# The last chunk of a DLRM tower by quarters of its samples instead of by halves of its features

**Profile.** One profiled execution on the slowest core, in us unless ns is written; L12 is line 12 of the kernel. 1 busy time (PEld: TensorE's weight loads), 2 busy tenths in 40 slices (PEclk: granted clock), 3 DMA queues, 4 the chain that ended last, 5 costly groups with the idle time before them and its releaser, 6 DMA issues.

```text
span 105.8 us, 3691 instructions
## 1 busy us (share of the span) xinstructions
PE 97.3 (92%) x1554; PEld 86.3 (81%) x1554; DVE 74.7 (71%) x193; ACT 55.0 (52%) x150; POOL 67.0 (63%) x75
## 2 busy tenths in 40 slices
PE   3898999999999679999999999999992799999993
PEld 3765886888888579999988899899881699999991
DVE  2189999999999799981765786373189279471732
ACT  4053737965961960300794785331187489181631
POOL 2787777777777777777777777777777777000000
DMA  1899998994992159622222221222222222100000
GB/s 21 246 255 268 248 262 164 249 225 71 279 203 56 53 90 413 243 56 56 67 65 56 64 56 53 59 56 64 64 53 56 68 51 62 35 0 6 0 0 0
DMA packets 4872, 11.62 MB, mean 110 GB/s; under 512 B 2100, under 2 KB 2236, under 8 KB 4728
## 3 DMA queue, kind: packets, MB, share of 16 engines
q1 hardware_dynamic: 2680, 6.93, 22.8%
q0 software_dynamic: 2176, 4.46, 18.4%
HBM read 11.24 MB, written 0.00 MB: 106 GB/s over the span
## 4 chain that ended last, share of the span: by engine, by line
PE 70%; DVE 12%; DMA 5%; issue 4%; POOL 3%; ACT 3%; POOLq 1%; ACTq 0%
PE acc L502 14%; PE acc L455 13%; PE acc L592 12%; PE wide L547 6%; DVE onehot L743 6%; PE tp L515 6%; PE acc L630 5%; DVE low L760 5%; PE wide L582 4%; PE wide L566 3%; DMA rows<-in_tbl_dram,idx 3%; POOL rows L431 3%; DMA ids_int<-in_ids_picked_dram 2%; PE wide L445 2%; PE tp L592 2%
## 5 line engine op out<-in xcount | busy, mean ns | idle before, releaser
L431 POOL DMA_INDIRECT rows<-in_tbl_dram,idx x68 | 66.3, 974 | 21.7 <-issue 19.8
L455 PE MATMUL acc<-onehot,high 125*128 125x512 f32 x48 | 18.2, 400 | 0.5 <-DVE onehot L743 0.3
L455 PE MATMUL acc<-onehot,low 125*128 125x512 f32 x48 | 17.6, 393 | 0.1
L502 PE MATMUL acc<-onehot,high 125*128 125x256 f32 x64 | 16.7, 297 | 0.0
L743 DVE TENSOR_SCALAR onehot<-wanted,rownum 125x1024 fp32r<-125x1024 f32 x24 | 16.4, 750 | 0.0
L502 PE MATMUL acc<-onehot,low 125*128 125x256 f32 x64 | 15.7, 282 | 0.0
L899 ACT CAST high<-table 125x1024 fp32r<-125x1024 f32 x10 | 10.4, 1050 | 8.8 <-PE acc L455 7.4
L287 DVE COPY pairs<-wide 26x64 f32<-26x64 f32 x48 | 10.4, 216 | 5.9 <-PE wide L547 5.4
L592 PE MATMUL acc<-pairs,w_sb 128*128 128x128 f32 x112 | 14.0, 278 | 0.0
L515 PE MATMUL tp<-ident,rows 128*128 128x128 f32 x64 | 10.1, 277 | 3.5 <-DMA rows<-in_tbl_dram,idx 2.0
L592 PEld LDWEIGHTS acc<-pairs,w_sb 128*128 128x128 f32 x112 | 13.0, 192 | 0.1
(11 more groups left out here) (61 smaller groups left out, 109.0 us busy)
## 6 DMA issues: line engine op xcount, KB each, us to landing
table<-in_tbl_dram SPq DMA_DIRECT2D x10, 448.0 KB
rows<-in_tbl_dram,idx POOLq DMA_INDIRECT x68, 3.5
w_sb<-in_w_dram SPq DMA_DIRECT2D x1, 1024.0 KB, 5.3
table<-in_tbl_dram SPq DMA_DIRECT2D x10, 52.0 KB
w_sb<-in_w_dram SPq DMA_DIRECT2D x1, 512.0 KB, 6.5
pairs<-in_dense_dram SPq DMA_DIRECT2D x4, 8.0 KB
pairs<-stage SPq DMA_DIRECT2D x4, 8.0 KB
pairs<-stage SPq DMA_DIRECT2D x4, 10.5 KB
```

Source lines behind the costliest of these rows:

```text
L431: pool.indirect_dma_start(row(c, t), None, gathered[t - K], bass.IndirectOffsetOnAxis(ap=idx[:, c, t - K:t - K + 1].bitcast(U32), axis=0), ...
L455: return nc.tensor.matmul(acc[:, pick_bank(p, t), :], part[:, p % 2, t, k, :], onehot[:, (HOT[p] + k) % HOTBUFS, t, :], start=start, stop= ...
L502: last = nc.tensor.matmul(acc[:, pick_bank(p, t), cols], part[:, p % 2, t, k, :], onehot[:, (HOT[p] + k) % HOTBUFS, t, cols], start=(k == ...
```

**Timings so far.**

- median of 3 runs: 108.3 us (108.22 to 109.67)
- profiled execution, its own time: 107.65 us
- its span: 105.8 us
- PE (TensorE matmul) busy: 97.3 us, 92% of the span
- PEld (TensorE weight load) busy: 86.3 us, 81%
- DVE (VectorE) busy: 74.7 us, 71%
- ACT (ScalarE) busy: 55.0 us, 52%
- POOL (GpSimd) busy: 67.0 us, 63%
- 85 to 90 us: PE, DVE, ACT busy: 5.00, 4.57, 4.58 us
- 95 to 100 us: PE, DVE, ACT busy: 5.00, 2.33, 2.29 us
- granted TensorE clock, every stretch from 55 us: 1.00
- copies products to `pairs`, 26x64, DVE / ACT: 216 / 204 ns each

**Computes.**

```python
e = jnp.stack([tbl_0[ids[:, 0]], ..., tbl_26[ids[:, 26]]], axis=1)      # 512 x 27 x 128, f32
z = jnp.einsum('bnd,bmd->bnm', e, e)[:, i, j]                           # i, j = triu_indices(27, k=1): 351 pairs
h = jnp.concatenate([z, dense_ctx], axis=1)                             # 512 x 367
h = jnp.maximum(h @ W_top1 + b_top1, 0.0)                               # 512
h = jnp.maximum(h @ W_top2 + b_top2, 0.0)                               # 256
y = h @ W_top3                                                          # 512 x 1
```

**Modification.** The last chunk has a first gather of one feature alone (table 2), and then 16 gathers, four for each quarter of 32 samples. Each of the 16 fetches four features of the quarter at once, from tables that are joined in memory; VectorE adds the offsets to the indices. Each quarter is transposed, copied to `embT`, multiplied one sample in each matmul, and copied to `pairs`. The products of the low ten features of the second half are taken apart (`low_gram`). The last chunk's first layer is divided into the samples of three quarters and those of the last one. The second half of chunk 1's layer 2 stands behind all four parts of chunk 2's `gram`. ScalarE's order changes like VectorE's, which is shown. The old functions of the last chunk (`last_transposes`, `early_gram`, `late_gram`, `early_out`, `late_out` and what goes with them) are gone.

```diff
+        def quarter_row(q, f):
+
+            return rows[:, (LASTC * (F - K) + 1 + q * TGROUP + f) % ROWBUFS, :]
...
+        def quarter_out(copy, q, part):
+
+            b0 = LASTC * P + q * PART
+            a = K + 1 + part * HALF * TGROUP
+            return copy(embT[:, b0:b0 + PART, a:a + HALF * TGROUP],
+                        tp[:, part, 0:HALF, :].rearrange("d f (i m) -> d m (f i)", m=PART))
...
+        def later_out(copy, q, s):
+
+            b0 = q * PART + s * STRIP
+            for j in range(QUADS):
+                n = first_upper(j)
+                last = copy(pairs[QUAD * j:QUAD * j + kept_rows(j), LASTC, :, b0:b0 + STRIP],
+                            found_later(q)[QUAD * s:QUAD * s + kept_rows(j), :, n:n + 2 * TILES - 1:2]
+                            .rearrange("p g r -> p r g"))
             return last
...
+            pool.wait_ge(s_offset, 1)
+            for q in range(QUARTERS):
+                for f in range(TGROUP):
+                    m = 1 + q * TGROUP + f
+                    pool.wait_ge(s_tp, groups_before(LASTC * (F - K) + m - ROWBUFS))
+                    pool.indirect_dma_start(
+                        quarter_row(q, f), None, joined[f],
+                        bass.IndirectOffsetOnAxis(ap=idx[:, LASTC, m:m + 1].bitcast(U32), axis=0),
+                    ).then_inc(s_quarter[q][f // HALF], 16)
...
+            def quarter_transposes(q, part):
+
+
+                pe.wait_ge(s_quarter[q][part], 16 * HALF)
+                if q == 0:
+                    pe.wait_ge(s_emb[part], (ALONE_GROUP + 1) // 2)
+                else:
+                    pe.wait_ge(s_qemb[part], q)
+                for n in range(HALF):
+                    last = nc.tensor.transpose(tp[:, part, n, :], quarter_row(q, part * HALF + n), ident[:, :])
+                last.then_inc(s_qtp[part], 1)
...
+            def low_gram():
+
+                pe.wait_ge(s_emb[ALONE_GROUP % 2], (ALONE_GROUP + 1) // 2)
+                for g in range(PART // 2):
+                    for s in range(QUADS):
+                        b = LASTC * P + WHOLES * PART + s * (PART // 2) + g
+                        last = nc.tensor.matmul(found_low()[QUAD * s:QUAD * s + LOW, g, :],
+                                                embT[:, b:b + 1, 0:LOW].rearrange("d o t -> d (o t)"),
+                                                embT[:, b:b + 1, 1:LOW + 1].rearrange("d o t -> d (o t)"),
+                                                start=True, stop=True)
+                last.then_inc(s_lowgram, 1)
+
+            def quarter_gram(q):
+
+                for e in range(2):
+                    pe.wait_ge(s_qemb[e], q + 1)
+                    if q == 0:
+                        pe.wait_ge(s_pairs[e], REGIONS * STAGED + 1)
+                    if q == 2:
+                        pe.wait_ge(s_pairs[e], REGIONS * LASTC)
+                    if q == 3:
+                        pe.wait_ge(s_qpairs[e], 1)
+                for g in range(STRIP):
+                    for s in range(QUADS):
+                        b = LASTC * P + q * PART + s * STRIP + g
+                        place = found_first()[:, q] if q < WHOLES else found_later(q)
+                        last = nc.tensor.matmul(place[QUAD * s:QUAD * s + F - 1, g, :],
+                                                embT[:, b:b + 1, 0:F - 1].rearrange("d o t -> d (o t)"),
+                                                embT[:, b:b + 1, (1 if q < WHOLES else LOW + 1):F]
+                                                .rearrange("d o t -> d (o t)"), start=True, stop=True)
+                last.then_inc(s_qgram, 1)
...
+            def last_layer1(o, b0, b1):
+
+
+                if b0 == 0:
+                    bank_free(LASTC, o)
+                for r in range(TILES):
+                    last = nc.tensor.matmul(h1_bank(LASTC, o)[:, b0:b1], w1_sb[:, r, o * P:(o + 1) * P],
+                                            pairs[:, LASTC, r, b0:b1], start=(r == 0), stop=(r == TILES - 1))
+                if b1 == P:
+                    last.then_inc(s_h1, 1)
...
             transposes(14)
             layer2(1, (0, 1))
             gram(2, 0, 0)
-            layer2(1, (2, 3))
             gram(2, 0, 1)
             transposes(15)
             gram(2, 1, 0)
+            gram(2, 1, 1)
+            layer2(1, (2, 3))
+            quarter_transposes(0, 0)
+            quarter_transposes(0, 1)
             layer3(1)
-            gram(2, 1, 1)
-            transposes(16)
-            transposes(17)
-            early_gram(0)
-            early_gram(1)
-            early_gram(2)
-            layer1(2, h1_order(2)[0:2])
-            transposes(18)
-            layer1(2, h1_order(2)[2:4])
+            low_gram()
+            quarter_gram(0)
+            quarter_transposes(1, 0)
+            quarter_transposes(1, 1)
+            quarter_gram(1)
+            layer1(2, h1_order(2))
+            quarter_transposes(2, 0)
+            quarter_transposes(2, 1)
             layer2(2, (0, 1))
-            last_transposes()
+            quarter_gram(2)
             layer2(2, (2, 3))
-            late_gram(0)
-            late_gram(1)
+            quarter_transposes(3, 0)
+            quarter_transposes(3, 1)
             pe.wait_ge(s_moved[LASTC % 2], moved_count(LASTC))
             for e in range(2):
-                pe.wait_ge(s_pairs[e], REGIONS * LASTC + len(EARLY_PARTS))
-            for o in h1_order(LASTC):
-                bank_free(LASTC, o)
-                layer1_tiles(LASTC, o, range(TILES - LATE_TILES))
-            for n in range(LATE_TILES):
-                r = TILES - LATE_TILES + n
-                for e in range(2):
-                    pe.wait_ge(s_late[e], n + 1)
-                for o in h1_order(LASTC):
-                    layer1_tiles(LASTC, o, range(r, r + 1))
+                pe.wait_ge(s_qpairs[e], 2)
+            ready = (QUARTERS - 1) * PART
+            order = h1_order(LASTC)
+            last_layer1(order[0], 0, ready)
+            quarter_gram(QUARTERS - 1)
+            for o in order[1:]:
+                last_layer1(o, 0, ready)
+            layer3(2)
+            for e in range(2):
+                pe.wait_ge(s_qpairs[e], QUARTERS - 1)
+            for o in order:
+                last_layer1(o, ready, P)
             layer2(LASTC)
-            layer3(2)
             layer3(LASTC)
...
+            dve.wait_ge(s_ids, 16)
+            for f in range(TGROUP):
+                begins = 0
+                for i in range(1, TGROUP):
+                    begins += gathered[1 + f * TGROUP + i - 1].shape[0]
+                    part = idx[i * PART:(i + 1) * PART, LASTC, 1 + f:1 + PARTS:TGROUP]
+                    last = nc.vector.tensor_scalar(part, part, begins, None, ALU.add)
+            last.then_inc(s_offset, 1)
...
+            def quarter_transposed(q):
+                dve.wait_ge(s_qtp[0], q + 1)
+                quarter_out(nc.vector.tensor_copy, q, 0).then_inc(s_qemb[0], 1)
+
+            def low_staged():
+                dve.wait_ge(s_lowgram, 1)
+                dve.wait_ge(s_moved[LASTC % 2], moved_count(LASTC - 2))
+                for s in (0, 1):
+                    last = low_out(nc.vector.tensor_copy, s)
+                last.then_inc(s_lowout[0], 1)
+
+            def first_quarters():
+                dve.wait_ge(s_qgram, WHOLES)
+                for s in (0, 1):
+                    last = first_stage_out(nc.vector.tensor_copy, s)
+                last.then_inc(s_stage[0], 1)
+                for s in (0, 1):
+                    last = first_out(nc.vector.tensor_copy, s)
+                last.then_inc(s_qpairs[0], 1)
+
+            def later_quarter(q):
+                dve.wait_ge(s_qgram, q + 1)
+                for s in (0, 1):
+                    last = later_out(nc.vector.tensor_copy, q, s)
+                last.then_inc(s_qpairs[0], 1)
...
             h1_blocks(1, h1_order(1))
             transposed(14)
-            h2_block(1)
             gram_out(2, 0)
             staged(2, 1)
-            transposed(16)
+            h2_block(1)
+            quarter_transposed(0)
             y_row(1)
-            parted(2, 1)
-            early_stage(0)
-            early_columns(0)
-            early_stage(1)
-            early_stage(2)
-            early_columns(2)
-            h1_blocks(2, h1_order(2)[0:2])
-            transposed(18)
-            h1_blocks(2, h1_order(2)[2:4])
-            dve.wait_ge(s_tp, END + 1)
-            end_out(nc.vector.tensor_copy, 0).then_inc(s_embend[0], 1)
-            early_columns(1)
+            rest_out(2, 1)
+            low_staged()
+            quarter_transposed(1)
+            first_quarters()
+            h1_blocks(2, h1_order(2))
+            quarter_transposed(2)
+            later_quarter(2)
+            quarter_transposed(3)
             h2_block(2)
-            late_part()
+            later_quarter(3)
+            y_row(2)
             h1_blocks(LASTC, h1_order(LASTC))
             h2_block(LASTC)
```

(165 more changed lines are left out.)

72 lines of the change are left out of this document (9 added, 63 removed).

**Forecast.** The last gather's landing, about 91.9 us, and TensorE's tail behind it set the end: tail terms sum to 6.2 us, layer 2 starts 3.1 us earlier, 0.3 us is allowed for handovers, giving 105.5 us, between 104.4 and 107.0 us.

**After the run.** The edit cost 3.4% of the run time.

The changed kernel took 112.52 us (median of 5 runs, 112.25 to 116.39) where the kernel before took 109.16 us (108.22 to 110.29): a ratio of 1.034, interval 1.025 to 1.042. The ratio is taken over each kernel's fast executions alone, so it is not the quotient of these two medians. Each execution of the changed kernel had stretches in which TensorE's granted clock was 0.50 (1.2 instead of 2.4 GHz), by the mean clock 3.3 us at the least (0.985 over 110.4 us), and the profiled one, 116.39 us with a span of 114.6 us, had one more than the median, so its end is read at two clocks.

What follows compares the result with a forecast made beforehand.

Steps and rivals of the forecast that it cites:

- the tail behind the last gather's landing: TensorE's work from the last gather's landing to layer 2 of the last chunk: 6.2 us, layer 2 starting 3.1 us earlier.
- The price of layer 1's narrow pieces: Last chunk's divided layer 1: one block over 96 columns 0.67 us, by columns; 32 instructions over 32 columns 1.9 us.
- what could make it end slower: Divided layer 1 at 0.11 us an instruction takes back 2.5 us, delayed chunk 2 layers 1.5 us: about 109.2 us.
- The low products: Products of the low columns in the last chunk, added to its other products: about 1.4 us.
- The landing as the bound: Last gather lands near 91.9 us; before it, the removed products leave TensorE enough slack to arrive in time.
- all handovers ahead of it: More handovers per quarter before the last gather's landing: 0.3 us allowed.
- the products of the last two quarters: A quarter's products in the one-sample form on TensorE: 0.85 us in the tail.
- The copies of a quarter's products: 16 copies, eight per engine, about 1.4 us, covered by three more blocks of layer 1, 2.0 us.

**Why the prediction was wrong.**

The prediction was 105.5 us: about 3 us saved in the tail behind the last gather's landing. Measured were 112.5 us, 3.4% slower than before. The main cause is two costs of TensorE that the prediction had too small, each shown by leaving it out. With the last chunk's layer 1 undivided the kernel took 110.4 us; with the 64 matmuls of the low products and their copies left out it took 109.4 us; with both, 106.9 us, 0.973 of the kernel before (0.964 to 0.982). What is left without both is 2.7% faster than before, about the gain forecast for the whole; but the low products are work that the change needs, so this kernel shows what they cost and is no replacement.

**The price of layer 1's narrow pieces** is the step that failed at the end. The prediction took 0.083 us for an instruction over 96 columns, by columns, and an estimated 0.06 us over 32, by doubling the 0.030 us of a matmul with 64 weight columns: together 4.6 us. Measured were 0.112 us (16 instructions in 1.79 us) over 96 columns and 0.112 and 0.119 us (1.79 and 1.90 us) over 32: the full price of 128 columns. In the kernel without the low products, whose clock held through this part, the 64 instructions took 7.6 us, 3.0 us above the sum. Each instruction loads 128 weight columns, whatever number of columns it then works on, and the row of before (1.79 us for 16) could not tell the two apart, since both numbers were 128 there. The 0.030 us could not be doubled either: these matmuls wrote the two halves of the partitions in turn, and very likely two of them ran side by side, which no run isolated. The prediction had named this price among what could make it end slower: 2.5 us back, and 1.5 us from later handovers, about 109.2 us (109.5 us with the 0.3 us for handovers that its forecast has and this sum lacks). That lies within 2% of the kernel before; more than 2% slower had a chance of 0.06.

The Trainium skill's page "TensorE: Matmul & The Clock Gate", section "LDWEIGHTS (loading the stationary operand)", gives a weight load as the number of weight columns divided by 1.2, in ns, whatever the contraction: by estimate 107 ns for 128 columns. The trace agrees: runs of 16 instructions took 112 to 119 ns an instruction with 32, 96 and 128 moving columns alike.

**The low products** are the second mis-sized term. They were put at 1.4 us without a working; their 128 instructions at the 0.013 us of the products with 26 columns would be 1.6 us. Measured were 3.2 us from the first to the start of what follows. The matmuls themselves were not dear: within a burst 25 weight loads with ten columns took 0.30 us, 12 ns each. But between the bursts TensorE paused for 0.2 to 0.3 us at a time, with no semaphore to wait for, four of them 1.0 us together; the prediction had none. Behind them stood a gap of 1.37 us in the middle of quarter 0's products; without them that gap is gone.

**The landing as the bound** was the step that failed in the middle. The sum of the tail began at the last gather's landing, about 91.9 us by the prediction and about 91.2 us in the trace, on the ground that the removed products leave TensorE enough slack to arrive in time, with 0.3 us for all handovers ahead of it. There was no such slack. In the kernel before TensorE ran from 83.1 us to the last transposes at 92.1 us without waiting, and by the prediction's own figures the products ahead of them only fell from 3.9 us (the old form's 7.8 us less the 3.84 us of the late ones) to 3.8 us (three quarters at 0.81 us and the 1.4 us), while 0.9 us of chunk 2's layer 2 was moved ahead of them. In the changed kernel TensorE came to the last transposes at 97.7 us. It lost 2.5 us in two gaps, 1.8 us more than forecast in the low products, 0.6 us waiting for ScalarE's copy of quarter 1, and 1.9 us in chunk 2's layer 1 at half clock (5.46 instead of 3.57 us). Removing products only helps if the engine they are removed from reaches the point on time; the replacement has as many matmuls as the old form, 128, and 64 low ones more.

**The clock** is the part that the prediction did not weigh. Of the changed kernel no execution of six kept 1.00, and the profiled one fell to 0.50 at 86.1 us, behind a stretch of one-sample products of 10 and 26 columns. It is not the main cause: with about 2.5 us of matmuls added in the gaps two executions kept 1.00 and still took 111.5 and 111.7 us, about 4 us above those of before at the same clock. Against the median of 112.5 us this makes it worth about 1 us, an estimate. With layer 1 undivided, four executions at a mean clock of 1.00, 0.984, 0.969 and 0.954 took 108.6, 109.5, 111.3 and 112.5 us. What brings the fall was not isolated. The gaps alone do not: it came as well where they were filled, and where the order without them was put back, though TensorE stood still there too (busy 3.75 of the 5.60 us ahead of the fall). The low products alone do not either: without them it came near 79.6 us, and without them and with layer 1 undivided near 10 us, far ahead of the last chunk. And the kernel before kept 1.00 from 80 to 85 us with TensorE busy 2.44 of 5 us.

**The gaps** are waits that no semaphore ends: they stand inside a run of matmuls that began long before. Three findings point to the supply of TensorE's instructions. Filled with other work, about 1.1 us and 1.5 us at full clock, the gaps shrank to 0.38 us and to nothing, with the median unmoved. The trace's queue of instruction transfers, which moves packets of 16 KB, lands one at 76.95 us and one at 84.86 us, 1.42 and 1.43 us before the two gaps end. And the gaps keep their place in the program, not in time: in the changed kernel and in the five others that show it the first stands behind the same, 1099th, weight load of the trace, whatever was added, moved or left out around it, and ends 1.3 to 1.6 us behind the landing of such a packet; the second stands behind the 1353rd in both kernels that have it. That the wait is for these packets is argued from this, not shown by a run of its own; that the short pauses within the low products are of the same kind is not shown. The Trainium skill's page "Runtime: NRT & Kernel Launch", section "Instruction fetch mechanics", says that instructions are refilled in blocks of 16 KiB, 256 instructions, and that crossing a boundary is mostly hidden. The size agrees with the packets of the trace. If the gaps are such crossings, they were not hidden here, with 1.09 and 1.37 us.

**What was right**: the products of the last two quarters, in the one-sample form, take 0.65 to 0.7 us each at full clock (0.85 us forecast), against 3.84 us for the late products before. The gathers still end at the same time: the last is issued at 88.69 us instead of 88.57 us. The copies of a quarter's products take 1.6 us (1.4 us forecast).

**What to carry to other kernels.**

Before a matmul is divided along its moving columns, find out which of its two sizes sets its price: where a 128-column weight load comes with each piece, a piece of 32 columns costs as much as one of 128, and the division pays only if the waits it hides are longer than the second pass (here 2.3 us of waiting, 0.98 and 1.28 us, against 3.6 us). A rate read from matmuls that stand side by side on different output partitions is no rate for one that fills the array. A run of very thin matmuls is to be priced with its pauses, not by its columns alone. And before work is counted as slack ahead of a landing, look whether the engine waits for that landing at all.

**What the runs showed of the hardware.**

A matmul instruction with 128 weight columns took 112 to 119 ns in runs of 16 with 32, 96 or 128 moving columns. Thin matmuls with ten weight columns took 3.2 us for 128 instructions, 25 ns each, although their weight loads followed each other within 12 ns in a burst of 25; those with 26 columns took 13 ns each (64 in 0.81 us). In the middle of a run of thin matmuls TensorE stood still for 1.1 and 1.4 us with no semaphore to wait for, each gap behind the same weight load of the program in every kernel that showed it. And the clock fell to 0.50 for 3.4 to 6.8 us near 85 us with the gap of 1.37 us and without it, and near 80 us with no low products at all, while in the kernel before the same products of chunk 2, between longer matmuls, left it at 1.00 in the profiled execution.
